# The last pair of channels convolved in two halves of time, and four pairs of batches read ahead

### What is the reference?

```python
# layer 0: one causal filter K of 1024 lags per channel, from 64 complex decays
y = causal_conv(x, K) + x * D[:, None]
x = x + y * (t < len1[b])
# layer 1: session weights, a hidden layer of 128, back to 64 sources
h = gelu(einsum('bct,bch->bht', x * (c < chans[b]), W_sess[sid]) + b_sess[sid])   # exact gelu
o = einsum('bht,hs->bst', h, W2) + b2
x = x + o * (t < len2[b])
```

### What was edited?

The last pair of channels is convolved in two halves of time: the first half of time into the two free banks `ps_t`, masked and moved to `xc`, then the second half into its usual banks. The order of the first four steps of the last stage changes; they are now: first half of pair 0, first half of pair 1, second half of pair 0, second half of pair 1. The pair of channels ahead of the last (channels 60 and 61) isn't moved directly any more, but goes through DRAM. The rows read ahead are those of four pairs of batches instead of two, and only the last two channels of the third and fourth are read when everything is stored. The three products without a reader are gone.

```diff
-DIRECT = C - 4
+DIRECT = C - 2
...
-        def load_rows(queue, b, channels, done):
-            queue.dma_start(xc[b * C + channels.start:b * C + channels.stop, 0:2, :], xc_pairs[b, channels, 0:2, :]
+        def load_rows(queue, b, channels, done, pairs=slice(0, PG)):
+            queue.dma_start(xc[b * C + channels.start:b * C + channels.stop, pairs, :], xc_pairs[b, channels, pairs, :]
                             ).then_inc(done, 16)
...
-        def move_part(queue, c, g, n):
+        def move_part(queue, c, g, n, part, done):
 
             h = c % 2
-            to = xc[c:c + C + 1:C, n, :].rearrange("b (m v t) -> b m v t", v=2, t=P)[:, :, g ^ h, :]
-            queue.dma_start(to, xin[g * B + 2 * n:g * B + 2 * n + 2, (c // 2) % XRING, h]
-                            ).then_inc(direct_rows[n], 16)
+            to = xc[c:c + C + 1:C, n, :].rearrange("b (m v t) -> b m v t", v=2, t=P)[:, part, g ^ h, :]
+            queue.dma_start(to, xin[g * B + 2 * n:g * B + 2 * n + 2, (c // 2) % XRING, h, part]).then_inc(done[n], 16)
+
+        first_part, rest_part = slice(0, DUOS // 2), slice(DUOS // 2, DUOS)
 
         def finish_last(queue, g):
             for h in range(2):
+                queue.wait_ge(y_half, 1 + h)
+                for n in range(2):
+                    move_part(queue, C - 2 + h, g, n, first_part, direct_rows)
+            for n in range(XRING):
+                queue.wait_ge(y_stored[n], stores_of(n, DIRECT // 2))
+            load_rows(queue, g, slice(EARLY, DIRECT), late_rows)
+            for h in range(2):
                 queue.wait_ge(y_done, C - 1 + h)
-                move_part(queue, C - 2 + h, g, 0)
-                if h == 0:
-                    move_part(queue, C - 2 + h, g, 1)
+                for n in range(2):
+                    move_part(queue, C - 2 + h, g, n, rest_part, direct_rest)
                 store_part(queue, PAIRS - 1, h, g)
-                if h == 1:
-                    move_part(queue, C - 2 + h, g, 1)
+
+        def place(k):
+
+            return (k % 2, k // 2) if k < 4 else (k // 2, k % 2)
+
+        def columns(k):
+            half = place(k)[1]
+            return slice(half * HALF, (half + 1) * HALF)
+
+        def steps_of(q):
+
+            return 3 + q if q < 2 else 2 * q + 2
...
+            for b in range(2):
+                load_rows(sp, b, slice(DIRECT, C), last_rows, slice(2, PG))
 
 
             def load_pair(q):
-                need(sp, out_done, 2 * (q - PG) + 2)
+                need(sp, out_done, steps_of(q - PG) if q >= PG else 0)
                 sp.dma_start(xc[:, q % PG, :], xc_rows[q * P:(q + 1) * P, :]).then_inc(xc_loaded[q % PG], 16)
 
             def store_pair(q):
-                sp.wait_ge(out_done, 2 * q + 2)
+                sp.wait_ge(out_done, steps_of(q))
                 sp.dma_start(out_rows[q * P:(q + 1) * P, :], z[:, q % ZRING, :]).then_inc(stored[q % ZRING], 16)
 
-            for q in range(2, PG):
-                load_pair(q)
             for q in range(PAIRS):
                 if q + PG < PAIRS:
                     load_pair(q + PG)
...
-            for c in range(DIRECT, C - 2):
-                act.wait_ge(y_done, c + 1)
-                for n in range(2):
-                    for g in range(2):
-                        move_part(act, c, g, n)
-            for n in range(XRING):
-                act.wait_ge(y_stored[n], stores_of(n, DIRECT // 2))
-            for b in range(2):
-                load_rows(act, b, slice(EARLY, DIRECT), late_rows)
             finish_last(act, 1)
...
+                if i * PG + k == PAIRS - 1:
+                    for n in range(4):
+                        h, part = n % 2, slice((n // 2) * 2 * P, (n // 2 + 1) * 2 * P)
+                        if n < 2:
+                            dve.wait_ge(half_conv, h + 1)
+                        else:
+                            dve.wait_ge(conv_done, C - 1 + h)
+                        nc.vector.copy_predicated(
+                            xin[:, (PAIRS - 1) % XRING, h].rearrange("p m t -> p (m t)")[:, part], keep[:, h, part],
+                            (ps_t[:, h, ::-1] if n < 2 else ps_y[:, (2 * k + h) % 4, ::-1])[:, part]).then_inc(y_half if n < 2 else y_done, 1)
+                    return
...
+                def own_bank(h, low):
+
+                    return ps_y[:, 2 * (k % 2) + h, :] if low == 0 else ps_t[:, h, :]
+
+                def lags(w, n, c, low, high):
                     own = w[:, n, :].rearrange("p (m v t) -> p m v t", v=2, t=P)
-                    return own[:, (c + 1) // 2:(c + 1) // 2 + duos, (c + 1) % 2, :]
-
-                def duo_product(h, c):
-                    duos = (CH - c) // 2
-                    dst = ps_y[:, 2 * (k % 2) + h, 0:duos * P].rearrange("p (m t) -> p m t", t=P)
+                    return own[:, (c + 1) // 2 + low:(c + 1) // 2 + high, (c + 1) % 2, :]
+
+                def duo_product(h, c, low=0, high=DUOS):
+                    high = min(high, (CH - c) // 2)
+                    dst = own_bank(h, low)[:, low * P:high * P].rearrange("p (m t) -> p m t", t=P)
                     cols = slice(c * B, (c + 2) * B) if h == 0 else slice((CH - 2 - c) * B, (CH - c) * B)
                     if c >= SPLIT:
-                        return nc.tensor.matmul(dst, xf_of(i * PG + k)[:, h, cols], lags(wf, 2 * k + h, c, duos),
+                        return nc.tensor.matmul(dst, xf_of(i * PG + k)[:, h, cols], lags(wf, 2 * k + h, c, low, high),
                                                 start=False, stop=(c == CH - 2))
                     for t, (w, v) in enumerate(((wh, xh), (wl, xh), (wh, xl))):
-                        last = nc.tensor.matmul(dst, v[:, xs, h, cols], lags(w, (2 * k + h) % 4, c, duos),
-                                                start=(c == 0 and t == 0), stop=False)
+                        last = nc.tensor.matmul(dst, v[:, xs, h, cols], lags(w, (2 * k + h) % 4, c, low, high),
+                                                start=(c == 0 and t == 0),
+                                                stop=(low > 0 and c == CH - 2 * low - 2 and t == 2))
                     return last
 
-                def negative(h):
+                def negative(h, low=0, high=DUOS):
                     first = slice(0, B) if h == 0 else slice((CH - 1) * B, CH * B)
-                    nc.tensor.matmul(
-                        ps_y[(1 - h) * B:(2 - h) * B, 2 * (k % 2) + h, :].rearrange("p (m t) -> p m t", t=P),
-                        xf_of(i * PG + k)[:, h, first], lags(wf, 2 * k + h, -1, DUOS), start=False, stop=False)
+                    return nc.tensor.matmul(
+                        own_bank(h, low)[(1 - h) * B:(2 - h) * B, low * P:high * P].rearrange("p (m t) -> p m t", t=P),
+                        xf_of(i * PG + k)[:, h, first], lags(wf, 2 * k + h, -1, low, high), start=False, stop=False)
+
+                if i * PG + k == PAIRS - 1:
+                    middle = DUOS // 2
+                    for h in range(2):
+                        pe.wait_ge(wl_done, C - 1 + h)
+                        duo_product(h, 0, middle)
+                    for h in range(2):
+                        negative(h, middle)
+                    for h in range(2):
+                        for c in range(1, CH - 2 * middle - 1):
+                            last = duo_product(h, c, middle)
+                        last.then_inc(half_conv, 1)
+                    for h in range(2):
+                        for c in range(SPLIT):
+                            duo_product(h, c, 0, middle)
+                        negative(h, 0, middle)
+                        for c in range(SPLIT, CH - 1):
+                            last = duo_product(h, c)
+                        last.then_inc(conv_done, 1)
+                    return
 
                 if i + k == 0:
                     for h in range(2):
@@ -985,27 +1033,27 @@
             bodies_of(body1)
 
 
-            pe.wait_ge(xl_done, PAIRS)
-            for _ in range(3):
-                nc.tensor.matmul(ps_o[:, 0, :], ident[:], xf[:, 0, 0, :], start=True, stop=True)
-
-
-            pe.wait_ge(y_done, C)
+            pe.wait_ge(y_done, C - 2)
             pe.wait_ge(wb_masked, (BODIES - 1) * GROUP)
 
             def hidden(k):
-                q, half = k // 2, slice((k % 2) * HALF, (k % 2 + 1) * HALF)
+                q, half = place(k)[0], columns(k)
                 need(pe, hid_done, 2 * (k - 2) + 2)
                 if k % 2 == 0 and q == PAIRS - PG:
                     pe.wait_ge(wb_masked, B)
                 if k == 0:
                     pe.wait_ge(early_rows, 32)
                     pe.wait_ge(late_rows, 32)
-                    pe.wait_ge(direct_rows[0], 128)
-                elif k == 2:
-                    pe.wait_ge(direct_rows[1], 128)
-                elif k % 2 == 0 and q > 1:
-                    pe.wait_ge(xc_loaded[q % PG], 16 * (q // PG + (q % PG > 1)))
+                if k < 2:
```

(30 more changed lines are left out.)

### Where does the old version spend its time?

How to read it: one execution, slowest core, us unless ns; L and a number is a source line. 1 busy time by engine, 2 the same in 40 slices (tenths; PEclk the granted TensorE clock), 3 DMA queues, 4 the chain that set the end, 5 groups by cost and what they waited for, 6 DMA issues and landing times.

```text
span 412.0 us, 6629 instructions
## 1 busy us (share of the span) xinstructions
PE 389.1 (94%) x2178; PEld 257.0 (62%) x2178; DVE 309.2 (75%) x575; ACT 236.2 (57%) x327; POOL 130.8 (32%) x167
## 2 busy tenths in 40 slices
PE   2599989999999999999999999998999999999994
PEld 1568777887887888788788878874333323333331
DVE  6879669977977877977878776552778777777876
ACT  4875564656647547546555553543666666566562
POOL 6401001043012011102100201231567667667665
PEclk9999999999999999999999999999999999999999
DMA  5477989899899898798797897935598989988894
GB/s 113 124 250 247 207 265 300 226 298 290 227 303 299 219 305 268 228 325 249 226 339 212 248 330 213 293 74 153 133 288 266 272 292 265 274 278 276 264 309 169
DMA packets 94288, 102.13 MB, mean 248 GB/s; under 512 B 9142, under 2 KB 78014, under 8 KB 94254
## 3 DMA queue, kind: packets, MB, share of 16 engines
q1 hardware_dynamic: 61694, 85.55, 68.9%
q10 hardware_dynamic: 32560, 16.16, 14.5%
HBM read 67.77 MB, written 33.85 MB: 247 GB/s over the span
## 4 chain that ended last, share of the span: by engine, by line
PE 79%; DMA 6%; DVE 5%; ACTq 3%; ACT 2%; issue 2%; SPq 1%; POOL 0%; DVEq 0%; POOLq 0%
PE ps_y L934 31%; PE ps_y L1011 15%; PE ps_t L1019 14%; PE ps_y L931 7%; PE ps_y L940 6%; PE ps_t L878 5%; DMA wf<-kr 4%; ACTq L236 1%; DVE wl L789 1%; ACTq L498 1%; PE ps_k L885 1%; DMA xc<-xin 1%; DVE z L859 1%; DMA ld<-in_L_cond_log_dt 1%; DVE xin L793 1%
## 5 line engine op out<-in xcount | busy, mean ns | idle before, releaser
L934 PE MATMUL ps_y<-wh,xh 128*128 128x384 f32 (+2 forms) x320 | 109.6, 342 | 2.1 <-DVE wl L789 1.4
L612 ACT ACTIVATE wf<-ps_y,cols 128x512 f32<-128x512 f32 x128 | 77.4, 688 | 54.8 <-PE ps_y L1011 54.7
L934 PE MATMUL ps_y<-wl,xh 128*128 128x384 f32 (+2 forms) x320 | 104.4, 326 | 0.0
L934 PE MATMUL ps_y<-wh,xl 128*128 128x384 f32 (+2 forms) x320 | 104.2, 326 | 0.0
L487 POOL TENSOR_TENSOR z<-z,xc 128x512 f32<-128x512 f32 x63 | 79.9, 1268 | 45.6 <-DVE z L859 45.5
L462 POOL TENSOR_TENSOR wb<-ws,cols 64x128 f32<-64x128 f32 x64 | 32.8, 512 | 154.3 <-DVE xin L793 105.6
L525 ACT COPY xf<-ps_t 128x1024 f32<-128x1024 f32 x29 | 29.5, 1016 | 90.7 <-PE ps_t L878 89.1
L789 DVE TENSOR_TENSOR wl<-wf,wh 128x896 fp32r<-128x896 f32 x62 | 69.0, 1120 | 5.5 <-ACT wh L558 5.1
L859 DVE SCALAR_TENSOR_TENSOR z<-ps_t,b_col,tmask 128x512 f32<-128x512 f32 x64 | 47.7, 747 | 32.2 <-PE ps_t L1019 32.2
L1011 PE MATMUL ps_y<-xc,wb 64*128 64x512 f32 x256 | 63.9, 615 | 2.0 <-DMA xc<-xin 1.0
L747 DVE TENSOR_TENSOR xl<-xf,xh 128x1024 fp32r<-128x1024 f32 x30 | 36.7, 1225 | 36.7 <-ACT xh L534 36.2
(11 more groups left out here) (148 smaller groups left out, 318.4 us busy)
## 6 DMA issues: line engine op xcount, KB each, us to landing
wf<-kr SPq DMA_DIRECT2D x31, 1024.0 KB, 7.6
xcd<-xin SPq DMA_DIRECT2D x126, 128.0 KB, 6.2
out<-z SPq DMA_DIRECT2D x31, 512.0 KB, 5.3
xc<-xcd SPq DMA_DIRECT2D x30, 512.0 KB, 4.4
xin<-in_x ACTq DMA_DIRECT2D x116, 128.0 KB, 5.9
xin<-in_x SPq DMA_DIRECT2D x12, 128.0 KB, 3.1
wf<-kr SPq DMA_DIRECT2D x4, 256.0 KB, 4.3
ws<-in_L_cond_W_sess SPq DMA_DIRECT2D x2, 256.0 KB, 5.6
```

The source lines that it names most:

```text
L612: nc.scalar.activation(hid[:, k % 4, b, :], ps_h[:, k % 2, b, :], ACT.Gelu, bias=cols[:, k // 2, b:b + 1]).then_inc(hid_done, 1)
L934: last = nc.tensor.matmul(dst, v[:, xs, h, cols], lags(w, (2 * k + h) % 4, c, duos), start=(c == 0 and t == 0), stop=False)
```

### How fast was the old version?

| | |
|---|---|
| median of 3 runs | 412.88 us |
| the profiled execution | 413.73 us, span 412.0 us |
| TensorE matmul busy | 389.1 us (94%) |
| VectorE, ScalarE, GpSimd busy | 309.2, 236.2, 130.8 us |
| TensorE busy 271 to 280 | 9.00 of 9.00 us |
| TensorE busy 280 to 290 | 8.49 of 10.00 us (2.74 of it three products that nothing reads) |
| TensorE busy 300 to 330 | 29.95 of 30.00 us |
| DMA share 240 to 260, 271 to 280, 280 to 290, 300 to 330 | 0.95, 0.40, 0.57, 0.90 |

### Faster or slower?

Change in run time: +1.1%.

| | before | changed |
|---|---|---|
| median | 412.75 us (4 runs, 412.01 to 413.29) | 417.24 us (4 runs, 416.12 to 419.01) |
| ratio to before | | 1.0112 (95% interval 1.0094 to 1.013) |
| profiled execution | 413.73 us, span 412.0 us | 416.42 us, span 414.5 us |

The changed kernel is slower by 4.5 us.

The account below looks back on a forecast made before the run. It took the handoff, last masked half of y through its moves to the first GELU, as the bound; 1.5 us gained there was mostly given back at the fifth pair's load, sum about 0: 412.7 us, 8 in 10 between 411.4 and 413.8.

Parts of the forecast that it names:

- The handoff: Last convolution to last stage: first product waits only for early halves and DRAM rows; first GELU near 283.3, 1.5 us earlier.
- the sum: Fifth pair's product at 297.3 to 298.5 against 297.77: about 0, between 0.5 us gained and 0.7 lost.
- the forecast gain of 1.5 us: Start of the last stage: first GELU near 283.3 instead of 284.81.
- The length of the last convolution: Last pair's convolution: smaller matmuls and separated negative products, 0.5 to 1 us more, less 0.3 us for the smaller mask.
- neither term: Last convolution: more, smaller matmuls and negative products no longer side by side, together 0.5 to 1 us; smaller mask, 0.3 less.
- The fifth pair: Last stage: load waits for the third addition, about 293.8; rows land at 298.2, TensorE wants them at 296.3.
- From there on nothing differs.: After the fifth pair's product in the last stage: no further difference, 0 us.
- The rival for slower: Last convolutions: 1 MB of rows read at 95% DMA delays them another 1 us, stall stays: 414.1 us; slower 0.20.

Follow-up runs that it names:

- the kernel with both edits: Changed kernel with the first four steps in the old order and late rows of the first two pairs only: 413.04 us, ratio to before 1.0016.

### Why was the prediction wrong?

The prediction said 412.7 us, no change, with a range up to 413.8 us; measured were 417.24 us against 412.75 us. The main cause is two waits of TensorE for rows, 3.40 us at the start of the last stage and 2.22 us before the fifth pair of batches. The second is new. The first is what the change was to take away: the kernel before had no useful product there for 3.5 us either, 0.98 us of it idle and the rest filled with products that nothing reads; the wait stayed, behind a convolution that had become longer. With the first four steps in their old order and the late rows (channels 48 to 61, read from DRAM shortly before the last stage) cut to two pairs of batches, all else of the change kept, the kernel took 413.04 us, ratio to before 1.0016 (0.9989 to 1.0044).

- **The handoff.** The prediction took the rows that come through DRAM as in time for the end of the convolution, and had the first GELU 1.5 us earlier. This step failed, and it is the one that mattered: the late rows had gone from 12 channels of two pairs (2 x 96 KB) to 14 channels of four pairs (2 x 224 KB), and no term of the sum priced them. They were issued at 278.36 and landed 6.08 us later, 3 us after the convolution had ended; the first GELU came 1.04 us later on the clock of the trace, 1.7 us later counted from the start of the last convolution. That is 3.2 us away from the forecast, by far the largest error of the sum. With late rows of two pairs alone the wait fell to 0.36 us and the first GELU came 1.9 us earlier than in the changed kernel. That is still only 0.2 us earlier than in the kernel before: the forecast gain of 1.5 us isn't there even without this wait, by the next point.
- **The length of the last convolution.** Estimated at 0.5 to 1 us more, measured 1.85 us more (8.89 against 7.04 us from its start to the last mask). The chain shows its parts with the late rows of two pairs; the kernel before shows the same parts for the pair of channels ahead of the last. The products with reduced precision, 48 instead of 30 and 12 of them of only 128 columns, take 5.84 us instead of 4.92; the negative products take 1.73 us instead of 1.01; the products with the longest lags take 1.30 us instead of 1.10. So 0.9 us of the 1.85 is the price of more and smaller matmuls, 0.7 us that of negative products that no longer run side by side, and 0.2 us was in neither term. In the changed kernel this was hidden behind the late rows; with both waits gone it takes most of the forecast gain, so that the kernel is as fast as before and not faster.
- **The fifth pair.** The prediction had the load of the fifth pair held up by the new order of steps, since the first pair is finished by the third addition instead of the second, and a stall of 1.9 us (298.2 against 296.3). The mechanism was right: the load took 4.55 us, the stall was 2.22 us, and with the steps alone in their old order the load went out 2 us earlier, the wait was gone and the kernel took 414.83 us. But it was booked against a gain that didn't exist; and its own rows, 298.2 against 297.77, make 0.4 us of loss, where the sum says about 0.
- **"From there on nothing differs."** The prediction had no term for the clock of TensorE, although the change also left out three products that nothing reads, which stood in the gap of the handoff, and opened a second gap. In the kernel before, leaving out only these three cost 1.3 us (414.21 us, ratio 1.0031, 1.0016 to 1.0046). In one trace of the changed kernel the clock fell to 1.2 GHz behind both gaps, in another it stayed full behind both. The one with the full clock ends 3.2 us later than the kernel before, counted from the start of the last convolution: that much is the two waits, less what the later stage gives back. The one with the low clock ends 5.7 us later, and 1.6 us of the difference is its stretch behind the second gap; the 0.7 us of the first were made up by rows that landed earlier. How the median divides isn't shown: the one execution at a clock of 0.998 took 415.49 us and those at 0.982 to 0.989 took 418.18 to 419.17 us, but filling both gaps with idle products, which kept the clock up, gave 416.78 us with a spread up to 420.23 us, a ratio of 1.0109 that can't be told from the 1.0112 of the changed kernel.
- **The rival for slower.** It named the early rows of four pairs, read while DMA is 95% busy, as a delay of the last convolutions. That didn't happen: in the changed trace these reads took 10.1 and 14.6 us to land, but TensorE was busy in every one of the 10.0 us stretches from 220 to 280, and the last convolution even began at 272.43 instead of 273.08. The slower side came, by another way than the one named.

### What carries over to other kernels?

When a wait on the path is exchanged for another, price every transfer that the new wait names, with its size and what shares the queues with it at that moment; "it is issued earlier" isn't "it is there". When steps are interleaved to start earlier, look for who waits for the first item to be complete: here a load four pairs ahead had 4.8 us for a 4.4 us transfer, and moving its release back by one step made a wait of 2.2 us. Products that nothing reads, standing in a wait of TensorE, may be holding its clock; before they are removed or the wait is lengthened, look at the granted clock behind the gap. A kept clock alone is no gain if the next load then sets the time, as it did when the gaps of the changed kernel were filled.

### What did the runs show of the hardware?

Gaps of 2.05 to 3.62 us in which TensorE did nothing were followed by a stretch at 1.2 GHz in some executions and not in others: five of seven such gaps in five traces were. The profiled execution of the changed kernel had gaps of 3.40 and 2.22 us and a granted clock of 1.00 behind both (its one stretch at 1.2 GHz lies far earlier, between 20 and 60 us, where the mean is 0.96); another of the same kernel had gaps of 2.91 and 2.05 us and 0.72 behind both. Of the 2.5 us between these two executions of one kernel, 1.6 us came from the second stretch; the first cost 0.7 us, made up by rows that landed earlier. The Trainium skill ("TensorE: Matmul & The Clock Gate", What's actually happening) says that the state depends on how busy the engine has recently been, and that the point of the change varies from run to run. The two traces agree with the second: the longer gaps had no stretch behind them, the shorter ones had.

The late rows moved slowly for their size. Doubled in pairs, those issued by ScalarE took 6.08 us to land, and 5.27 to 5.32 us in three other traces with four pairs, while the same channels of two pairs cost TensorE a wait of only 0.36 us. The DMA share and GB/s over 278 to 285 in 40 slices, first of the changed kernel, then of the kernel with both edits:

```profile
DMA  0000000396045799988959999479879998644999
GB/s 0 12 0 9 3 3 9 47 187 47 0 117 211 304 328 187 141 94 94 117 85 164 181 178 135 67 97 117 70 70 97 152 217 202 182 123 138 211 190 161
```

```profile
DMA  0000000939697010002998899800000000008988
GB/s 9 3 9 3 3 9 0 234 164 281 211 287 141 6 15 9 12 0 53 184 176 123 140 208 357 240 18 12 0 12 0 12 0 12 0 20 164 181 135 132
```

In the second the rows are one burst that is over after 280.3 (slice 13), well before the next transfers keep the engines busy (from slice 18). In the first the engines stay busy from 279.9 on at often only 70 to 180 GB/s, with the rows, the moves and the stores of the first channel of the last pair in flight together. Why the packets go so slowly there wasn't tried.
